# A layer's token stage: a batch's two row blocks by a seven-product Strassen form

### What does this kernel compute?

```python
x = x + x @ W0.T + 0.5 * (x @ A0[lab0[b]]) @ B0.T          # 5 labels, rank 32
x = x + x @ (quantised(W1 + d) + d).T    # d = 0.5 * B1 @ A1, 8 levels
x = x + x @ W2.T + 0.5 * (x @ A2[lab2[b]]) @ B2.T          # 5 labels, rank 32
logits = x @ Wr.T + 5 * onehot(lab7[b])                    # 8 experts, best two by softmax
x = x + x @ W3.T + 2 * sum over e of gate[e] * (x @ A3[e].T) @ B3[e].T
```

### Which lines change?

The two tiles of a batch become one pair. The 256 rows by 1024 features of a batch are a 2 x 2 block matrix (A11, A12, A21, A22), the 1024 x 1024 part of the table another (B11 to B22). Their product is formed by the Winograd variant of Strassen's scheme: seven products M1 to M7 of 128 rows by 512 inner by 512 columns, in place of eight. The sums of the left blocks (S1 to S4) are made for every batch on VectorE, those of the right blocks (T1 to T4) once, in the fold's last passes. M1, M6, M5 and M7 are copied out of their banks by ScalarE as they accumulate, and four output quarters are a bank plus such a copy, added on VectorE. The 64 selected and 136 narrow columns (E1, E2) stay an ordinary product, 200 columns wide. The splits of the right operands are given to the last full pass of the fold and to the first pair; the small pass that stood behind the last full one now stands ahead of it, and the transposes of the fourth layer's expert weights move ahead of the last seven full passes. One tile of `x` is loaded at a time, and each output quarter is stored by itself.

```diff
-    B2_PASS, U_PASS = KT - 1, 3 * KT + 1
+    B2_PASS, U_PASS = KT - 1, 3 * KT
...
+    SEL_W, EH, EL, E_PITCH = 2 * R, 2 * R, 2 * R + NR, 2 * R + NR + LABELS * R
+    E_W = EL
+    STEPS = ("M1", "E1", "E2", "M2", "M4", "M6", "M5", "F11", "M7", "F21", "F22", "M3", "F12")
+    LEFT = ("A12", "A11", "A21", "A22", "S3", "S2", "S1", "S4")
+    SUMS = ("S1", "S3", "S2", "S4")
...
+    OUTS = ("C11", "C21", "C22", "C12")
...
+    RIGHT = (("B11", 0), ("B21", 0), ("T4", 0), ("B11", 1), ("B21", 1), ("T4", 1), ("B11", 2), ("B21", 2), ("T4", 2),
+             ("B11", 3), ("T2", 0), ("T1", 0), ("T2", 1), ("T1", 1), ("T2", 2), ("T1", 2), ("B21", 3), ("T4", 3),
+             ("T2", 3), ("T1", 3), ("T3", 0), ("T3", 1), ("T3", 2), ("T3", 3), ("B22", 0), ("B22", 1), ("B22", 2),
+             ("B22", 3))
...
+            return {"B11": cm[:, k, 0:HD], "B21": cm[:, HALF + k, 0:HD], "B22": cm[:, HALF + k, HD:D],
+                    "T1": t1[:, k], "T2": t2[:, k], "T3": cm[:, k, HD:D], "T4": t4[:, k]}[op]
...
+        RAW = {"A11": xr[0][:, 0:HALF], "A12": xr[0][:, HALF:KT], "A21": xr[1][:, 0:HALF], "A22": xr[1][:, HALF:KT],
+               "S2": xr[0][:, 0:HALF], "S4": xr[0][:, HALF:KT], "S3": xr[1][:, 0:HALF], "S1": xr[1][:, HALF:KT]}
+        SLOT = {"A11": 0, "S3": 0, "A12": 1, "S1": 1, "A21": 2, "S2": 2, "A22": 3, "S4": 3}
...
+        PART_OF = {"M1": 0, "M6": 1, "M5": 2, "M7": 3, "C11": 0, "C12": 1, "C22": 2, "C21": 3}
...
+        BANKS = {"X": acc[:, 0, 0:BANK], "E1": acc[:, 0, BANK:BANK + E_W], "Y": acc[:, 0, 2 * BANK:3 * BANK],
+                 "W": acc[:, 1, 0:BANK], "Z": acc[:, 1, BANK:2 * BANK], "E2": acc[:, 1, 2 * BANK:2 * BANK + E_W]}
+        E_BANK = (BANKS["E1"], BANKS["E2"])
...
+        def pair_schedule(eng, pair):
+            pair(0, True, True)
             with eng.Fori(1, BATCH - 1) as b:
+                pair(b, False, True)
+            pair(BATCH - 1, False, False)
...
+            wait_used(act, last, 1)
+            right_high("B11", 0)
+            right_high("B21", 0)
+            right_high("T4", 0)
...
+                copy_part("M1", "X")
+                done("E1")
+                left_high(b, "S3")
+                if first:
+                    vb_high(0)
+                v_high(0)
+                if first:
+                    vb_high(1)
...
+                copy_part("M6", "X")
+                if first:
+                    for k in range(HALF):
+                        right_high("T3", k)
+                    for k in range(HALF):
+                        right_high("B22", k)
                 if ahead:
+                    act.wait_ge(sel_ready, b * 2 + (SEL_FIRST + 2))
+                    sel_high()
+                copy_part("M5", "Z")
                 if ahead:
+                    left_high(b, "A12", 1)
+                g_high(1)
+                copy_part("M7", "X")
+                if ahead:
+                    left_high(b, "A11", 1)
+                    left_high(b, "A21", 1)
+                    done("M3")
+                    left_high(b, "A22", 1)
...
+            def right_sums(k):
+                dve.wait_ge(t_sum, sum_count("T1", k))
+                add_or_take(t2[:, k], operand("B22", k), t1[:, k], ALU.subtract, t_sum)
+                add_or_take(operand("T3", k), operand("B22", k), operand("T3", k), ALU.subtract, t_sum)
+                dve.wait_ge(t_sum, sum_count("T2", k))
+                add_or_take(t4[:, k], operand("B21", k), t2[:, k], ALU.subtract, t_sum)
+            def right_low(op, k):
+                dve.wait_ge(r_hd, right_count(op, k))
+                dve.tensor_tensor(right_lo(op, k), operand(op, k), right_hi(op, k).bitcast(F32),
+                                  ALU.subtract).then_inc(r_split, 1)
...
+            def left_sums(b):
+                dve.wait_ge(x_tr, b * 4 + 4)
+                add_or_take(RAW["S1"], RAW["A21"], RAW["A22"], ALU.add, l_sum)
+                add_or_take(RAW["S3"], RAW["A11"], RAW["A21"], ALU.subtract, l_sum)
+                dve.wait_ge(l_sum, count(b, SUMS, "S1"))
+                add_or_take(RAW["S2"], RAW["S1"], RAW["A11"], ALU.subtract, l_sum)
+                dve.wait_ge(l_sum, count(b, SUMS, "S2"))
+                add_or_take(RAW["S4"], RAW["A12"], RAW["S2"], ALU.subtract, l_sum)
...
+            others_low(slice(KT - 1, KT), 3)
+            dve.wait_ge(acc_free, 2 + PASSES)
+            right_sums(3)
+            right_low("B21", 3)
+            sel_low(4, slice(KT - 1, KT))
+            dve.wait_ge(vb_hd, 2)
...
+                def out(name, bank, step, copied):
+                    done(step)
+                    dve.wait_ge(part_copied, count(b, COPIES, copied))
+                    part = parts[PART_OF[name]][:]
+                    dve.tensor_tensor(part, BANKS[bank], part, ALU.add).then_inc(out_ready, 1)
+                if not first:
+                    left_sums(b)
+                v_copy(0)
+                left_low(b, "S3")
+                if first:
+                    right_low("T4", 3)
+                v_low(0)
+                if first:
...
+                v_copy(1)
+                left_low(b, "S2")
+                m_low(0)
+                v_low(1)
+                if first:
+                    right_low("T2", 3)
+                best_two(0)
+                m_low(1)
+                gated(0)
+                if first:
+                    right_low("T1", 3)
+                left_low(b, "S1")
+                best_two(1)
+                left_low(b, "S4")
+                gated(1)
+                if first:
+                    dve.tensor_tensor(b3_lo[:], b3_f[:], b3_hi[:].bitcast(F32), ALU.subtract).then_inc(b3_done, 1)
+                g_low(0)
+                if first:
+                    for k in range(HALF):
+                        right_low("T3", k)
                 if ahead:
+                    x_turn(b, 0, 1)
+                    sel_low(b + (E_FIRST + 1))
+                out("C11", "Y", "F11", "M1")
+                if ahead:
+                    left_low(b, "A12", 1)
+                g_low(1)
+                if first:
+                    for k in range(HALF):
+                        right_low("B22", k)
+                if ahead:
+                    x_turn(b, 1, 1)
+                    left_low(b, "A11", 1)
+                out("C21", "W", "F21", "M7")
+                if ahead:
+                    left_low(b, "A21", 1)
+                out("C22", "X", "F22", "M5")
+                if ahead:
+                    left_low(b, "A22", 1)
+                out("C12", "Z", "F12", "M6")
...
             with pe.Fori(0, KT // 2 - 1) as i:
                 for h in range(2):
                     m = i * 2 + h
...
                     pe.wait_ge(acc_free, m + 2 * KT + 3)
                     for k in range(KT):
                         tile_of(2, k, k, h, three_pairs(2, (h + 1) % 2))
-            pe.wait_ge(b3_in, 16 * E)
-            pe.wait_ge(w_split, splits(2 * KT - 1))
-            for k in range(KT):
-                last = turn_tile(aux[:, k * P:(k + 1) * P], b3_raw[:, k].rearrange("p e r -> p (e r)"))
-            last.then_inc(b3_t, 1)
-            one_pass(2, 3 * KT, 3 * KT - 1)
             pe.wait_ge(u_done, 1)
-            pe.wait_ge(acc_free, PASSES)
+            pe.wait_ge(acc_free, U_PASS + 1)
             small_pass(2, U_PASS)
+            one_pass(2, 3 * KT + 1, 3 * KT - 1)
...
-            def tile(t, b, h, finish, ahead):
-                s = 1 - h
-                def products(k, slot, banks):
...
+            def pair(b, first, ahead):
+                def product(bank, name, op, ks, start=False):
+                    slot = SLOT[name]
+                    for k in ks:
+                        if first:
+                            pe.wait_ge(r_split, right_count(op, k))
+                        last = three(BANKS[bank], (left_hi[:, slot, k, :], left_lo[:, slot, k, :]),
+                                     (right_hi(op, k), right_lo(op, k)), start=start and k == 0)
                     return last
+                def others(h, ks):
+                    for k in ks:
+                        if first:
+                            pe.wait_ge(e_split, 2 if k < KT - 1 else E_FIRST)
+                        slot = SLOT[(("A11", "A12"), ("A21", "A22"))[h][k // HALF]]
+                        last = three(E_BANK[h], (left_hi[:, slot, k % HALF, :], left_lo[:, slot, k % HALF, :]),
+                                     (e_hi[:, k, :], e_lo[:, k, 0:E_W]), start=k == 0)
+                    return last
+                def finish(bank, h, half):
+                    cols = slice(half * HD, (half + 1) * HD)
+                    pe.matmul(BANKS[bank], vm[h][:], vb_hi[:, cols], start=False, stop=False, skip_group_check=True)
+                    pe.matmul(BANKS[bank], vm[h][:], vb_lo[:, cols], start=False, stop=False, skip_group_check=True)
+                    three(BANKS[bank], (hgt_h[h][:], hgt_l[h][:]), (b3_hi[:, cols], b3_lo[:, cols]),
```

(291 more changed lines are left out.)

423 lines of the change are left out of this document (159 added, 264 removed).

### Where does the old version spend its time?

How to read it: one execution, slowest core, us unless ns; L and a number is a source line. 1 busy time by engine, 2 the same in 40 slices (tenths; PEclk the granted TensorE clock), 3 DMA queues, 4 the chain that set the end, 5 groups by cost and what they waited for, 6 DMA issues and landing times.

```text
span 628.9 us, 9376 instructions
## 1 busy us (share of the span) xinstructions
PE 621.1 (99%) x3502; PEld 600.0 (95%) x3502; DVE 333.9 (53%) x615; ACT 176.0 (28%) x315; POOL 61.8 (10%) x143
## 2 busy tenths in 40 slices
PE   8999999999999999999999999999999999999997
PEld 7999999899999999999999799999999999999996
DVE  3579998999989555010012384443444434333332
ACT  4442134354323163221122451111111111111112
POOL 2101100031002000000000051111111111111100
PEclk9999999999999999999999999999999999999999
DMA  9962220380000212000012011122222222220001
GB/s 263 256 189 75 67 68 1 54 264 1 2 1 0 23 13 35 8 1 0 0 38 54 9 35 45 57 68 67 67 67 67 67 67 67 67 67 33 33 35 67
DMA packets 57678, 37.67 MB, mean 60 GB/s; under 512 B 26668, under 2 KB 53292, under 8 KB 57652
## 3 DMA queue, kind: packets, MB, share of 16 engines
q1 hardware_dynamic: 57652, 37.31, 21.0%
HBM read 28.91 MB, written 8.39 MB: 59 GB/s over the span
## 4 chain that ended last, share of the span: by engine, by line
PE 89%; DVE 8%; DMA 2%; ACT 1%; SPq 0%; issue 0%; POOL 0%; DVEq 0%
PE acc L1080 45%; PE acc L1229 34%; PE acc L1217 4%; DVE q L848 2%; PE aux L1067 2%; PE acc L1274 1%; PE acc L1273 1%; DVE hg_lo L874 1%; DVE qtmp L847 1%; PE aux L1155 1%; DMA a_t<-in_L_cond_Wr_dram 1%; PE acc L1067 1%; DVE w_lo L752 1%; DMA w_raw<-in_L_cond_lora_B_w_dram 1%; DVE a_t L850 0%; DVE hg_lo L759 0%
## 5 line engine op out<-in xcount | busy, mean ns | idle before, releaser
L1229 PE MATMUL acc<-h_hi,xt_hi 128*128 128x408 f32 x384 | 98.5, 357 | 0.0
L1229 PE MATMUL acc<-h_lo,xt_hi 128*128 128x408 f32 x384 | 95.0, 348 | 0.0
L1229 PE MATMUL acc<-h_hi,xt_lo 128*128 128x408 f32 x384 | 94.9, 347 | 0.0
L1080 PE MATMUL acc<-hg_hi,w_hi 128*128 128x352 f32 (+2 forms) x384 | 87.2, 335 | 0.4 <-DVE hg_lo L759 0.4
L1080 PE MATMUL acc<-hg_lo,w_hi 128*128 128x352 f32 (+2 forms) x384 | 85.8, 331 | 0.0
L1080 PE MATMUL acc<-hg_hi,w_lo 128*128 128x352 f32 (+2 forms) x384 | 85.6, 330 | 0.0
L1229 PEld LDWEIGHTS acc<-h_hi,xt_lo 128*128 128x128 f32 x384 | 71.5, 188 | 0.2
L1229 PEld LDWEIGHTS acc<-h_lo,xt_hi 128*128 128x128 f32 x384 | 71.5, 188 | 0.1
L1229 PEld LDWEIGHTS acc<-h_hi,xt_hi 128*128 128x128 f32 x384 | 67.3, 189 | 1.5
L1080 PEld LDWEIGHTS acc<-hg_hi,w_hi 128*128 128x128 f32 x384 | 66.4, 188 | 1.7 <-DVE hg_lo L759 0.6
L1080 PEld LDWEIGHTS acc<-hg_hi,w_lo 128*128 128x128 f32 x384 | 67.3, 188 | 0.0
(11 more groups left out here) (178 smaller groups left out, 722.5 us busy)
## 6 DMA issues: line engine op xcount, KB each, us to landing
x_st<-in_x_dram SPq DMA_DIRECT2D x64, 128.0 KB, 2.9
g<-in_L_cond_W_dram SPq DMA_DIRECT2D x8, 512.0 KB, 7.3
w_st<-in_L_cond_W_dram SPq DMA_DIRECT2D x8, 512.0 KB, 4.5
a_t<-in_L_cond_weight_dram SPq DMA_DIRECT2D x8, 512.0 KB, 5.1
w_raw<-in_L_cond_weight_dram SPq DMA_DIRECT2D x8, 512.0 KB, 4.0
out_dram<-out_sb SPq DMA_DIRECT2D x8, 408.0 KB, 2.4
out_dram<-out_sb SPq DMA_DIRECT2D x8, 376.0 KB, 2.4
out_dram<-out_sb SPq DMA_DIRECT2D x8, 136.0 KB, 2.2
```

The lines of the kernel that those rows point to most:

```text
L1080: last = pe.matmul(acc[0:a.shape[-1], slot, bank * BANK:bank * BANK + c1 - c0], a[:, k, :], b[:, k, c0:c1], start=(at == 0 and n == 0), st ...
L1229: last = pe.matmul(acc[:, slot, bank * BANK:bank * BANK + PART], a[:, slot, k, :], b[:, k, c0:c0 + PART], start=(k == 0 and n == 0), stop= ...
```

### How long did it take before?

| | |
|---|---|
| time, median of 3 runs | 630.6 us (630.54 to 631.11) |
| profiled execution: time, span | 630.67 us, 628.9 us |
| TensorE busy | 621.1 us (99%), 3502 matmuls |
| TensorE weight loads busy | 600.0 us (95%) |
| VectorE busy | 333.9 us (53%) |
| ScalarE busy | 176.0 us (28%) |
| GpSimd busy | 61.8 us (10%) |
| granted TensorE clock | full speed in all 40 slices |

### What was expected?

TensorE's column stream was taken as the bound: 16 us saved over eight batches, less about 3 us in the first batch, tail unchanged, net about 13 us. Forecast 617.5 us, range 611 to 625.

### Faster or slower?

Faster: a run takes 2.3% less time than it did.

The changed kernel takes 616.4 us (median of 4 runs, 615.58 to 616.53) against 630.7 us before: ratio 0.977, 95% interval 0.9753 to 0.9787, 14.3 us less. The profiled execution has a span of 614.7 us where the one before had 628.9 us.

A forecast was written before the change was run, and what follows sets the result against it.

The forecast's parts named there:

- A batch at 30.6 us: Token stage, per batch after the change: TensorE's matmul times sum to 30.6 against 32.6 us, 2.0 us saved.
- The floor under narrow matmuls: Narrow outputs on TensorE: a matmul takes no less than about 0.11 us; 52 narrow ones a batch take 5.7 us.
- sum of matmuls: TensorE per batch: 24.1 us for 104 matmuls of 512 columns, 5.7 for narrow ones, 0.8 for transposes and mixer matmuls.
- The added work of the other engines hides: Each batch: four more splits, four row-block sums, four output adds; VectorE grows from 13.12 to about 20.5 of 30.6 us, fitting.
- The first batch, about 3 us lost: First batch: 28 splits of T and B operands, 0.69 us each on VectorE, cost TensorE about 3 us.
- The fold's small pass ahead of its last full one: End of the fold: T and B operand splits run under the last full pass; the order got no separate price.
- the tail "taken as unchanged": End of the kernel: the tail was assumed to stay as before, with no time gained or lost.
- The route that would have made it slower: 200-column matmuls with new weight loads paced at 185 ns: 3.6 us more per batch, end near 646 us; slower 0.07.

### Why was the prediction right?

The forecast was 617.5 us (611 to 625), and 616.4 us were measured. The main cause is that TensorE has fewer columns to stream for a batch of 256 rows (seven products of 12 matmuls in place of eight), and from the second batch on nothing else sets the pace: two tiles took 32.58 us, a batch now takes 30.62 us, TensorE without a gap in both. With one more product made in each batch, eight in place of seven, the kernel took 637.9 us, 7.2 us slower than the kernel before; so the product left out carries more than the whole gain.

- **A batch at 30.6 us.** The sum was 104 matmuls of 512 columns at 0.232 us, 52 narrow ones at 0.11 us and 0.8 us of small ones. Measured: 0.229 and 0.111 us, and 30.62 us in all. The wide price came from matmuls of 408 and 440 columns, and the same price a column held to 512.
- **The floor under narrow matmuls.** It was read from transposes of 128 columns and from three matmuls of 208 among those that finished an old tile, at about 0.11 us, and without it the sum would have been about 1 us a batch too low. The forecast did not say what makes the floor. Cut from 200 to 136 columns, the narrow matmuls left the kernel at 615.95 us, no change; loading 64 weight columns in place of 128 as well took it to 600.3 us, with 0.064 us for each of them. That halves the output rows too; but in the changed kernel a matmul of 136 columns with all 128 weight columns and output rows adds only 0.06 us where its weights load under a long matmul before it. So in a run of like matmuls, each with weights of its own, one costs its columns or a weight load, whichever is longer. The Trainium skill, page "TensorE: Matmul & The Clock Gate", section "LDWEIGHTS (loading the stationary operand)", gives a load time in proportion to the weight columns, columns / 1.2 in ns; by that, 107 ns is the estimate for 128 columns. The traces agree with 111 ns, and for 64 columns they only show that the load is under the 64 ns of the matmul.
- **What regrouping costs.** The old form took a step's columns in three matmuls of 408, 3 x 0.185 = 0.555 us; the new form takes as many in two of 512 and a narrow one of 200, 2 x 0.229 + 0.111 = 0.569 us. Over 48 such steps that is about 0.7 us a batch given back, and it is why the new form with eight products is slower than the old one (33.34 against 32.58 us). The forecast had this in its sum of matmuls, but gave it no name.
- **The added work of the other engines hides.** VectorE was to grow from 13.12 to about 20.5 us a batch; it grew to 19.94 of 30.60 us, and after the first batch TensorE waits for nobody. The forecast's terms give more than it says: twelve operations at 0.69 us are 8.3 us, 21.4 in all. It left unsaid that two copies of outputs on VectorE (0.44 and 0.38 us a batch in the kernel before) go, which makes about 20.6.
- **The first batch, about 3 us lost.** It takes 33.62 us, 3.0 more than a later one. The forecast named the cause, the splits of the right operands, but worked out no size for it, so that its 3 us came out as 3.0 is partly luck. With eight of its right-operand splits left out, the kernel took 614.2 us, 2.2 us less; so most of it is VectorE, which makes the last splits of the right operands beside the gate and the transposes of the next rows, and is busy 30.40 of 33.54 us.
- **The fold's small pass ahead of its last full one.** The forecast let the first splits run under the last full pass and gave the order no price of its own. Put back behind it, the small pass made the kernel 621.15 us, 4.8 us slower: new waits of 2.2 us for VectorE, about 1.6 us at the half clock that followed them, and 0.5 us by which the first product started later; the last 0.5 us are open.
- **The step that was off: the tail "taken as unchanged".** The old token stage ran 1.5 us longer than eight times its pace, in its last 35 us, where the last tile's gate had few products beside it; a wait of 0.5 us for that gate is shown, the cause of the rest is not. The new order ends in a product and a finish that wait for nobody. The measured time lies 1.1 us under the forecast, about this much.

The route that would have made it slower, narrow matmuls paced like wide ones at 185 ns and an end near 646 us, did not occur: their pace is 111 ns.

### What carries over to other kernels?

Count a fast product scheme in time on TensorE and not in products: here a product in eight saved 2.7 us a batch, and about 0.7 us of it was lost to columns that no longer share a bank. Price each matmul of a run of like ones at the longer of its columns and its weight load (here 0.45 ns a column, and 0.11 us for 128 weight columns), and look for narrow runs in the trace before cutting wide banks apart. Work made once for a scheme belongs under the last stage that keeps TensorE busy, because waits at the change of stage can cost the clock too.

### What was not expected of the hardware?

- With the small pass put back, TensorE waited 0.7 and 1.2 us close together (busy 1.42 us of a stretch of 3.30), and then ran at a granted clock of 0.50, the 1.2 GHz level, for 3.3 us: narrow matmuls 0.21 us apart in place of 0.11. In the changed kernel, waits of 0.5 and 1.5 us some 6 us apart left the clock at 1.00 in that batch.
